# Edge scatters spread over a longer stretch, and adjacency groups begun later and set denser

## What was changed

Scatters: in phase 3 six instead of eight go with each tile, in the q loop one instead of three with each step, in the output projection six with each of the 10 tiles instead of the first seven; the remaining 24 are queued after it. The load of the table and the zeroing of `adj` come after those; the zeroing was ahead of the output projection. Groups: the first z tile with groups is the sixth (index 5), with four pairs instead of three, and each chunk of the self part has six pairs (the last one two) instead of four or five. The z loops of TensorE, ScalarE and VectorE are unrolled.

```diff
-Z_PAIRS = 3
+Z_FIRST = 5
+Z_PAIRS = 4
+S_PAIRS = 6
...
-KV_PLACED = 8 * T
-Q_PLACED = 3 * (T + 3)
-WO_PLACED = 6
+KV_PLACED = 6 * T
+Q_PLACED = T + 3
+WO_PLACED = 6 * T
...
         def self_pairs(o):
 
-            return Z_PAIRS * T + (PAIRS - Z_PAIRS * T) * o // KC
+            return min(PAIRS, Z_PAIRS * (T - Z_FIRST) + S_PAIRS * o)
...
                 pool.dma_start(xin[:, j, :], x_t[:, j, :]).then_inc(S[f"xin_in{j}"], 16)
-            pool.memset(adj[:], 0.0).then_inc(S["zeros_made"], 1)
...
                 wo_body(c, c % 2, None)
                 if c < T - 2:
                     wo_load(c + 2, c % 2)
-                if c < T - 3:
-                    wo_place(c)
-                if c == T - 3:
-                    table_load()
+                n = KV_PLACED + Q_PLACED + WO_PLACED // T * c
+                for k in range(n, n + WO_PLACED // T):
+                    place(k)
+            for k in range(KV_PLACED + Q_PLACED + WO_PLACED, PLACED):
+                place(k)
+            table_load()
+            pool.memset(adj[:], 0.0).then_inc(S["zeros_made"], 1)
...
                         m.then_inc(S["zp_ready"], 1)
-                    if pos not in (2, 6):
-                        group(Z_PAIRS * c + q // 2, (j + q // 2) % 2, q % 2)
-                        q += 1
-
-            chunk_loop(pe, z_body)
+                    if c >= Z_FIRST:
+                        group(Z_PAIRS * (c - Z_FIRST) + pos // 2, pos // 2 % 2, pos % 2)
+
+            steps_of(pe, z_body)
...
-                        if 3 * KC * (g - first + 1) <= (3 * k + n_pass + 1) * (last - first):
+                        if g < last and KC * (g - first + 1) * 3 <= (3 * k + n_pass + 1) * 2 * S_PAIRS:
                             group(g // 2, g // 2 % 2, g % 2)
...
             def z_body(c, j, conv):
-                if isinstance(c, int) and c == 1:
+                if c == Z_FIRST:
+                    dve.wait_ge(S["table_in"], 16)
+                    dve.wait_ge(S["wo_x"], T)
+                    dve.wait_ge(S["zeros_made"], 4)
                     for k in range(2):
                         dve.wait_ge(S[f"res_out{k}"], 16 * T // 2)
                 for q in range(Z_PAIRS):
-                    pair = Z_PAIRS * c + q
-                    one_hots(pair, (j + q) % 2)
-                    if q == 1 and not (isinstance(c, int) and c == 0):
+                    pair = Z_PAIRS * (c - Z_FIRST) + q
+                    if c >= Z_FIRST:
+                        one_hots(pair, q % 2)
+                    if q == 1 and c > 0:
                         z_low(c - 1, 1 - j)
-                    if isinstance(pair, int) and pair == 2:
-                        dve.wait_ge(S["zeros_made"], 4)
-                    if not (isinstance(pair, int) and pair < 2):
-                        add_pair(pair - 2, (j + q) % 2)
+                    if c >= Z_FIRST and pair > 1:
+                        add_pair(pair - 2, q % 2)
```

More of the change, by code:

```diff
@@ L59 @@
 PLACED = -(-E // P)
-KV_PLACED = 8 * T
-Q_PLACED = 3 * (T + 3)
-WO_PLACED = 6
-assert KV_PLACED + Q_PLACED + WO_PLACED * (T - 3) >= PLACED > KV_PLACED + Q_PLACED
+KV_PLACED = 6 * T
+Q_PLACED = T + 3
+WO_PLACED = 6 * T
 SW = 256.0
@@ L67 @@
 COLS = [(0, 512), (512, 512), (1024, N - 1024)]
-assert GROUPS <= P and Z_PAIRS * T < PAIRS
+assert GROUPS <= P and Z_PAIRS * (T - Z_FIRST) + S_PAIRS * KC >= PAIRS
 PLAIN = list(range(KC))
@@ L579, in wo_load @@
                 pool.dma_start(xin[:, j, :], x_t[:, c, :]).then_inc(S[f"xin_in{j}"], 16)
[L581 to L585, removed]
             def table_load():
@@ L965, in z_body @@
                 b = 4 - 4 * j
-                q = 0
                 for pos in range(KC):
@@ L1308, in z_body @@
             def z_body(c, j, conv):
-                copy_pair(Z_PAIRS * c, j)
+                if c >= Z_FIRST:
+                    copy_pair(Z_PAIRS * (c - Z_FIRST), 0)
                 if conv is not None and j == 0:
                     convert(7, conv, False)
-                copy_pair(Z_PAIRS * c + 1, 1 - j)
+                if c >= Z_FIRST:
+                    copy_pair(Z_PAIRS * (c - Z_FIRST) + 1, 1)
+                    copy_pair(Z_PAIRS * (c - Z_FIRST) + 2, 0)
                 act.wait_ge(S["zp_ready"], c + 1)
@@ L1316, in z_body @@
                                scale=1.0 / SW).then_inc(S["z_hi"], 1)
-                copy_pair(Z_PAIRS * c + 2, j)
-            chunk_loop(act, z_body)
+                if c >= Z_FIRST:
+                    copy_pair(Z_PAIRS * (c - Z_FIRST) + 3, 1)
+            steps_of(act, z_body)
             for o in range(KC):
-                for pair in range(self_pairs(o), self_pairs(o + 1) - 1):
+                full = self_pairs(o + 1) - self_pairs(o) == S_PAIRS
+                for pair in range(self_pairs(o), self_pairs(o + 1) - (1 if full else 0)):
                     copy_pair(pair, pair % 2)
@@ L1330, in _ @@
                                bias=colv[:, 0, o:o + 1]).then_inc(S["s_biased"], 1)
-                copy_pair(self_pairs(o + 1) - 1, (self_pairs(o + 1) - 1) % 2)
+                if full:
+                    copy_pair(self_pairs(o + 1) - 1, (self_pairs(o + 1) - 1) % 2)
                 if o % 2 == 0:
@@ L1787, in _ @@
                 wo_body(2 * i + 1, 1, i - 1)
-            dve.wait_ge(S["table_in"], 16)
-            dve.wait_ge(S["wo_x"], T)
             def one_hots(pair, par):
@@ L1827, in z_body @@
                 for q in range(Z_PAIRS):
-                    pair = Z_PAIRS * c + q
-                    one_hots(pair, (j + q) % 2)
-                    if q == 1 and not (isinstance(c, int) and c == 0):
+                    pair = Z_PAIRS * (c - Z_FIRST) + q
+                    if c >= Z_FIRST:
+                        one_hots(pair, q % 2)
+                    if q == 1 and c > 0:
                         z_low(c - 1, 1 - j)
-                    if isinstance(pair, int) and pair == 2:
-                        dve.wait_ge(S["zeros_made"], 4)
-                    if not (isinstance(pair, int) and pair < 2):
-                        add_pair(pair - 2, (j + q) % 2)
+                    if c >= Z_FIRST and pair > 1:
+                        add_pair(pair - 2, q % 2)
                 if conv is not None and j == 0:
                     convert(7, conv)
-            chunk_loop(dve, z_body)
+            steps_of(dve, z_body)
             for o in range(KC):
@@ L1842, in _ @@
                     one_hots(pair, pair % 2)
-                    if pair == Z_PAIRS * T + 1:
+                    if pair == Z_PAIRS * (T - Z_FIRST) + 1:
                         z_low(T - 1, 1)
```

## What the kernel has to compute

```python
xn = _layernorm(x, axis=-1)
# graph network: mean over the in-edges, twice
deg = segment_sum(ones, edge_dst, N); deg_inv = 1.0 / maximum(deg, 1.0)
agg = segment_sum(h[edge_src], edge_dst, N)
h1 = relu(h @ W_self0 + (agg * deg_inv[:, None]) @ W_neigh0 + b0)
# linear attention
q = x + x @ Wq.T + bq;  ks, vs = x + x @ Wk.T + bk, x + x @ Wv.T + bv   # two k and two v
q, ks = silu(q) + 0.5, silu(ks) + 0.5                                   # then norms per head
state = prod(ks^T vs);  out = layernorm(q @ state) @ Wo.T + bo
# x + graph + attention, then a mixture of experts (top 2 of 8) and a layernorm
```

## Baseline

| what | value |
|---|---|
| time, median of 3 runs | 1922.55 us (1920.13 to 1923.64) |
| the profiled execution: time, span | 1919.62 us, 1918.1 us |
| TensorE (PE) busy | 1734.7 us, 90% of the span |
| VectorE (DVE), ScalarE (ACT), GpSimd (POOL) busy | 57%, 31%, 26% |
| 157 scatters, L524: busy, mean of one, idle before them | 166.6 us, 1061 ns, 49.6 us |
| conversion of a weight piece on VectorE, L1442, two pieces at a time | 2.35 us |
| z_lo on VectorE, L1820 | mean 1.22 us |
| 745 to 865 us (z): PE, DVE, POOL busy of 120 us | 120.00, 82.45, 0.00 us |
| 865 to 985 us (self part): PE, DVE busy of 120 us | 115.08, 75.09 us |
| 380 to 505 us (phase 3): PE, POOL busy of 125 us | 114.75, 99.19 us |

### Its profile

The page is one execution under the profiler, slowest core; times in us unless marked ns, Lnnn a source line. Parts: engine busy times, 40 slices in busy tenths (PEclk is TensorE's granted clock), DMA queues, the critical chain, the costliest instruction groups (busy, mean ns, idle before and its releaser), DMA issues. The chain is left out here.

```text
span 1918.1 us, 29575 instructions
## 1 busy us (share of the span) xinstructions
PE 1734.7 (90%) x10116; PEld 957.1 (50%) x10116; DVE 1096.9 (57%) x2063; ACT 595.2 (31%) x816; POOL 500.0 (26%) x512
## 2 busy tenths in 40 slices
PE   7999999999999999999989999999939999999800
PEld 3454444444455544555545544444437766667500
DVE  6767868654576335676653312344447667776365
ACT  4432323222265301333221111001025556555311
POOL 2221121278645572000000000222221111111066
PEclk9999999999999999999999999999959999999955
DMA  5210101201110144111221111133168888888554
GB/s 226 81 55 23 45 23 45 78 23 44 45 44 22 36 147 131 44 44 63 85 76 54 60 44 44 66 125 105 55 263 286 302 307 310 300 302 304 213 180 146
DMA packets 68619, 232.38 MB, mean 121 GB/s; under 512 B 12352, under 2 KB 12608, under 8 KB 68544
## 3 DMA queue, kind: packets, MB, share of 16 engines
q1 hardware_dynamic: 39600, 141.80, 20.9%
q0 software_dynamic: 28944, 89.59, 13.4%
HBM read 187.02 MB, written 44.34 MB: 121 GB/s over the span
## 5 line engine op out<-in xcount | busy, mean ns | idle before, releaser
L755 PE MATMUL ps<-wslot,act_hi 128*128 128x512 f16 x1280 | 487.4, 381 | 4.3 <-DVE wslot L1442 1.8
L756 PE MATMUL ps<-wslot,act_hi 128*128 128x512 f16 x1280 | 487.2, 381 | 0.0
L757 PE MATMUL ps<-wslot,act_lo 128*128 128x512 f16 x1280 | 487.1, 381 | 0.0
L757 PEld LDWEIGHTS ps<-wslot,act_lo 128*128 128x128 f16 (+1 forms) x1280 | 125.7, 98 | 152.4 <-issue 2.5
L755 PEld LDWEIGHTS ps<-wslot,act_hi 128*128 128x128 f16 (+1 forms) x1280 | 125.7, 98 | 143.8 <-issue 5.1
L756 PEld LDWEIGHTS ps<-wslot,act_hi 128*128 128x128 f16 (+1 forms) x1280 | 125.7, 98 | 138.6 <-issue 1.9
L2022 DVE SCALAR_TENSOR_TENSOR wslot<-stage,wslot 128x1024 f16<-128x1024 f32 x128 | 152.9, 1223 | 52.9 <-ACT wslot L1398 52.4
L524 POOL DMA_INDIRECT bucket_rows<-pay,idx x157 | 166.6, 1061 | 49.6 <-issue 45.0
L1146 PE MATMUL ps<-xT_hi,wslot 128*128 128x256 f16 x544 | 149.0, 274 | 0.0
L1147 PE MATMUL ps<-xT_lo,wslot 128*128 128x256 f16 x544 | 149.0, 274 | 0.0
L1148 PE MATMUL ps<-xT_hi,wslot 128*128 128x256 f16 x544 | 148.9, 274 | 0.0
(11 more groups left out here) (299 smaller groups left out, 2915.8 us busy)
## 6 DMA issues: line engine op xcount, KB each, us to landing
stage<-in_weights SPq DMA_DIRECT2D x208, 512.0 KB, 4.9
moe_rows<-yo POOLq DMA_DIRECT2D x34, 512.0 KB
b_bc<-in_b SPq DMA_DIRECT2D x17, 512.0 KB, 6.3
xin<-in_x SPq DMA_DIRECT2D x10, 512.0 KB, 5.9
xin<-in_x POOLq DMA_DIRECT2D x10, 512.0 KB, 4.8
mixed<-mo POOLq DMA_DIRECT2D x10, 512.0 KB, 5.1
xm<-mixed POOLq DMA_DIRECT2D x10, 512.0 KB, 4.4
y<-yb POOLq DMA_DIRECT2D x10, 512.0 KB, 4.2
```

The lines of the kernel that those rows point to most:

```text
L755: pe.matmul(ps[:, b, :], lh, w_at(s, pos, 0, 0, 512), start=(pos == 0), stop=False)
L756: pe.matmul(ps[:, b, :], lh, w_at(s, pos, 1, 0, 512), start=False, stop=False)
L757: m = pe.matmul(ps[:, b, :], ll, w_at(s, pos, 0, 0, 512), start=False, stop=(pos == KC - 1))
```

## Expected

TensorE's work plus its waits bound the time; from the one-hots' start VectorE decides. Start near 800 less 8, plus 168, 19 and 8.4, gave 995.6 less 8 against 982.7: 5 us lost, so 1927 us, range 1913 to 1938.

## Timing with the edit

Change in run time: +0.28%.

The changed kernel takes 1928.07 us (median of 20 runs, 1922.65 to 1932.23) against 1922.9 us (20 runs, 1920.13 to 1924.7): a ratio of 1.0028, 95% interval 1.0021 to 1.0035, so 0.28% slower. The profiled execution has a span of 1924.8 us, 6.7 us longer than before.

A forecast was written before the change was run, and what follows sets the result against it.

The forecast's parts named there:

- Removed early waits of TensorE: Before z: waits for k_lo (4.9 us), first transposed q (3.5) and mo (3.3); 8 of these 11.7 us were to vanish.
- The gate: Start of the one-hots, after GpSimd's 30 scatters (41 us), about 5 us of landing and the zeroing: near 800 less 8.
- TensorE's wait in the sixth z tile: In the sixth z tile TensorE was to wait once, for roughly 10 us.
- VectorE's chain: From the first one-hot: one-hots and additions 168 us, z_lo and conversions 19, then 8.4 for two thirds of the last chunk.
- The balance: At the last addition: 995.6 less 8, against 982.7 us before, so 5 us lost.
- The 4.9 us wait for the last addition: TensorE's wait for the last addition to the adjacency; it was to change only its place, not vanish.
- The rival: Dense pairs: VectorE keeps pace, TensorE runs through with all upstream waits gone, about 1905 us; any faster outcome given 0.24.

## Looking back

### Why the prediction was right

**The main cause of the loss.** TensorE does begin z 17.9 us earlier, mainly because phase 3 has fewer scatters. But the scatters taken out of phase 3 and the q loop are put into the output projection and behind it, in GpSimd's queue, 24 beyond the six of the last tile, with the zeroing after them: from the last store of the projection at 740.2 us to the end of the zeroing at 793.8 us, 53.6 us, and only then, at 794.0 us, can the first one-hot be made. TensorE therefore waits 20.9 us in its sixth z tile. From the first one-hot VectorE decides, with its chain of 64 pairs of edge groups at 2.69 us and between them the low halves of z and the conversions of weights. TensorE falls behind its own pace in the chunks (17.5 us each on average over six of them, not 15.30), and the adjacency is ready about 199 us after the first one-hot, at 992.9 us instead of 983.2. With three scatters per step put back into the q loop, so that none is left behind the projection, the kernel takes 1905.84 us, 22.2 us less than the changed kernel and 0.9908 of the kernel before. The forecast of 1927 us named this mechanism; that it lies within 1.1 us of the measured 1928.07 is partly luck, as several of its terms were off and their errors offset each other.

**Step by step.**

- *Removed early waits of TensorE, "8 of these 11.7 us".* The mechanism was right, the size not: TensorE gained 17.9 us at the beginning of z. Phase 3 became 8.1 us shorter, where the wait rows had 4.9 us for k_lo and 1.8 us for the first weight piece of q, which the forecast did not count; the q loop became 4.6 us shorter, the projection 4.0, and 1.1 us were there ahead of phase 3, where the kernels do not differ. So the sum of recorded waits was a lower bound; why is not known. The thinned q loop itself gave nothing: with three scatters per step there again it took 135.04 us, against 135.05 with one. What counts is phase 3: with eight scatters per tile there again, and three per step, phase 3 took 118.42 us, as before the change, and the q loop 138.43. That the projection's 4.0 us come from the moved zeroing is argued from the wait for mo that went, not shown by a run that moves the zeroing alone.
- *The gate, that is the first one-hot, which waits for the scatters and the zeroing: "near 800 us less the 8".* Right as a number, 794.0 against 792, and right by two errors that mostly cancel, which is luck. The early gain does not pass through GpSimd: in the output projection, with six scatters a tile, its stores came 10.2 us apart (648.1 to 740.2 us for nine tiles) however early TensorE was, so its last store came 2.4 us earlier, not 8. Against that, the 30 scatters took 1.28 us instead of 1.38 us each (38.5 us in all, not 41), and the load was issued 3.15 us after the last one, not 5.
- *TensorE's wait in the sixth z tile, "roughly 10 us".* It was 20.9 us. This is the same error seen from the other end: TensorE arrived 10 us earlier than forecast, at a gate that came about when it was forecast. So the early gain bought nothing; it became waiting time.
- *VectorE's chain, 187 us to the last group, then 8.4 us.* The last one-hot came 189.6 us after the first (794.0 to 983.6), and the degree matmul 9.3 us after that: 198.9 instead of 195.6 us. Three kernels bear out the chain: with the zeroing moved to VectorE, which brought the first one-hot 6.1 us and the degree matmul 5.0 us earlier and the time to 1921.92 us, it was 200.1, with all scatters, the table and the zeroing where the kernel before has them (1922.4 us, the same as the kernel before) 198.1, and with only the scatters of the q loop put back 198.4 (the last two without the 4.0 us that VectorE waited for the fifth z tile). With half of the additions left out, and only then, it fell to 182.8 us, the dense chunks to 15.30 us, TensorE's own pace, and the time to 1914.58 us. Seven dense chunks took 14.8 us less than in the changed kernel, though its wait rows show only 8.5 us of small waits in the whole stretch.
- *The balance, "5 us lost".* At the degree matmuls it was 9.8 us; 1.7 us came back in them, another 1.4 us by the end of the span (6.7 us longer), and the medians differ by 5.2 us. Against the forecast the first one-hot came 2.0 us late and the chain took 3.3 us longer; what came back behind the degree matmuls, of which the forecast had nothing, made up for most of it. The 1.4 us have no cause that the runs show. The 4.9 us wait for the last addition, of which the forecast said that it only changes its place, is gone, as the last chunk has only four groups, in its first third.
- *The rival, that VectorE keeps pace and TensorE runs through at 1905 us.* It did not happen: the change made VectorE the limit. The 1905.84 us of the kernel with the q loop's scatters back are not this rival's either: its chain took 198.4 us, VectorE's pace.

### What to carry to other kernels

Moving work within an in-order queue is free only as long as nothing waits for its end: here the change brought TensorE to z 17.9 us earlier, and the same scatters, later in the same queue, held up VectorE until the gain was gone. Before spreading a side task out, follow it to its last piece and ask which engine starts there, and how long that engine needs from there to the end. And thin out only a stage in which somebody waits for the queue. In phase 3 TensorE did wait for GpSimd, and six scatters per tile instead of eight paid. In the q loop, before the change, GpSimd itself waited about 2.1 us for VectorE ahead of most square roots, with three scatters per step: taking two of them out gave TensorE nothing, and putting them back (1905.84 us) took 22.2 us off the time, as they were then no longer in the way at the end.

### What the runs showed of the hardware

- Zeroing 12800 float16 values per partition took GpSimd 10.78 us; VectorE did it in four pieces of 1.66, 1.66, 1.12 and 1.12 us, 5.56 us in all, as words of four bytes, as VectorE's timeline with the zeroing moved there shows:

```profile
733.48 1.66 DVE L1836 MEMSET adj<- 128x1920 uint32 x1 [0.35 <-issue]
...
754.08 1.12 DVE L1836 MEMSET adj<- 128x1280 uint32 x1 [0.21 <-issue]
```

  The Trainium skill says in "VectorE: DVE Perf Modes", section "Zero memsets can be issued as uint32 (trn2)", that a zero memset over 2-byte elements pays off as 4-byte words. These rows show that form, 1920 words where the piece has 3840 float16 values; what it saves against a float16 memset on VectorE no run here shows.

- After the wait of 20.9 us TensorE was granted a lower clock for a few microseconds. The stretches 795 to 800 and 800 to 805 us of the changed kernel (duration, then busy time and count of PE, PEld, DVE, ACT and POOL, then the granted clock, DMA share and GB/s):

```profile
795.00:800.00 5.00, 5.00 (x17) 2.09 (x17) 4.54 (x20) 0.60 (x1) 0.00 (x0) 0.59 0.02 5
800.00:805.00 5.00, 5.00 (x29) 2.67 (x28) 3.00 (x15) 0.67 (x2) 0.00 (x0) 1.00 0.00 0
```

  A mean of 0.59 is mostly the lower level, 1.2 GHz; 1.00 is 2.4 GHz. VectorE was the limit from there on, so what this alone cost cannot be read off; it was over by 800 us. At the degree matmuls the cost shows: before the change they follow a wait of 4.92 us, the clock from 985 to 990 us is 0.82, and 30 of them take 7.25 us; after it they follow no wait, and take 5.57 us at 1.00.
- An indirect DMA of 128 rows of 8 bytes holds GpSimd's queue for 1.26 us (0.96 busy, 0.30 between two) where nothing else disturbs it, and 1.38 us on average over the whole kernel before.
